# Two 16-head cross-attentions: the turned rounds of scores issued as two pairs of strips

## What was changed

Each round is issued as two pairs of strips: masks, three products and the shift of strips 0 and 1, then the same of strips 2 and 3. Each pair waits for the exponents of its own two banks of the round before. The matmuls are the same ones, in another order.

```diff
-                    if b or c:
-                        pe.wait_ge(p16_ok, NS * r)
-                    if n == 0:
-                        for g in range(NS):
-                            for i in range(TPB):
...
-                    for stationary, moving in ((HI, HI), (HI, LO), (LO, HI)):
-                        for g in range(NS):
-                            nc.tensor.matmul(bank[0:w, 4 + g, :], keys16[n][stationary][strip(g), b, at:at + w],
-                                             q16[moving][strip(g), b, :],
-                                             start=(n == 1 and stationary == moving), stop=False,
-                                             skip_group_check=True)
-                    for g in range(NS):
-                        nc.tensor.matmul(bank[0:w, 4 + g, :], shift_cols[strip(g), at:at + w],
-                                         shiftT[strip(g), b, 0:S], start=False, stop=True, skip_group_check=True)\
-                            .then_inc(sT16_in_psum, 1)
+                    for pair in range(NS // 2):
+                        strips = (2 * pair, 2 * pair + 1)
+                        if b or c:
+                            pe.wait_ge(p16_ok, NS * (r - 1) + 2 * pair + 2)
+                        if n == 0:
+                            for g in strips:
+                                for i in range(TPB):
...
+                        for stationary, moving in ((HI, HI), (HI, LO), (LO, HI)):
+                            for g in strips:
+                                nc.tensor.matmul(bank[0:w, 4 + g, :], keys16[n][stationary][strip(g), b, at:at + w],
+                                                 q16[moving][strip(g), b, :],
+                                                 start=(n == 1 and stationary == moving), stop=False,
+                                                 skip_group_check=True)
+                        for g in strips:
+                            nc.tensor.matmul(bank[0:w, 4 + g, :], shift_cols[strip(g), at:at + w],
+                                             shiftT[strip(g), b, 0:S], start=False, stop=True, skip_group_check=True)\
+                                .then_inc(sT16_in_psum, 1)
```

More of the change, by code:

```diff
@@ L1125, in scores_turned @@
-                    for stationary, moving in ((HI, HI), (HI, LO), (LO, HI)):
-                        for g in range(NS):
-                            nc.tensor.matmul(bank[0:w, 4 + g, :], keys16[n][stationary][strip(g), b, at:at + w],
-                                             q16[moving][strip(g), b, :],
-                                             start=(n == 1 and stationary == moving), stop=False,
-                                             skip_group_check=True)
-                    for g in range(NS):
-                        nc.tensor.matmul(bank[0:w, 4 + g, :], shift_cols[strip(g), at:at + w],
-                                         shiftT[strip(g), b, 0:S], start=False, stop=True, skip_group_check=True)\
-                            .then_inc(sT16_in_psum, 1)
+                    for pair in range(NS // 2):
[5 more added lines that the diff above has]
+                                for i in range(TPB):
+                                    first = RK * g + at
+                                    nc.tensor.matmul(bank[0:w, 4 + g, i * P:(i + 1) * P],
+                                                     mask_half[:, TPB * b + i, first:first + w], neg_huge[:],
+                                                     start=(i == 0), stop=False, skip_group_check=True)
+                        for stationary, moving in ((HI, HI), (HI, LO), (LO, HI)):
[8 more added lines that the diff above has]
+                                .then_inc(sT16_in_psum, 1)
```

## The computation

```python
def _L2_xattn_ref(q, k, v, mask, Wq, bq, Wk, bk, Wv, bv, Wo, bo):
    ...
    qh, kh, vh = (proj(q, Wq, bq), proj(k, Wk, bk), proj(v, Wv, bv))
    scores = jnp.einsum('bhqd,bhkd->bhqk', qh, kh) / math.sqrt(DH)
    scores = jnp.where(mask, -jnp.inf, scores)
    attn = jax.nn.softmax(scores, axis=-1)
    out = jnp.einsum('bhqk,bhkd->bhqd', attn, vh)
    out = out.transpose(0, 2, 1, 3).reshape(b, -1, D)
    return out @ Wo + bo
...
x = x + _L2_xattn_ref(_layernorm(x), ctx_1024, ctx_1024, mask_Bx16xSxS2_bk1, ...)
...
x = x + _L3_xattn_ref(_layernorm(x), ctx_1024, ctx_1024, ...)   # the same without a mask
```

## The kernel as it stood

| | before |
|---|---|
| time, median of 3 runs | 525.74 us (523.96 to 530.76) |
| profiled execution: its time, its span | 523.4 us, 521.7 us |
| TensorE busy | 448.0 us, 86% of the span |
| VectorE busy | 327.4 us, 63% |
| ScalarE busy | 240.4 us, 46% |
| share of the chain that ended last: TensorE, VectorE, ScalarE | 73%, 14%, 6% |
| mean granted clock of TensorE | 0.913 of full speed |

### Profiler output for the unedited kernel

One profiled execution on the slowest core, in us unless ns is written; L12 is line 12 of the kernel. 1 busy time (PEld: TensorE's weight loads), 2 busy tenths in 40 slices (PEclk: granted clock), 3 DMA queues, 4 the chain that ended last, 5 costly groups with the idle time before them and its releaser, 6 DMA issues.

```text
span 521.7 us, 8129 instructions
## 1 busy us (share of the span) xinstructions
PE 448.0 (86%) x2832; PEld 332.7 (64%) x2833; DVE 327.4 (63%) x763; ACT 240.4 (46%) x462; POOL 99.3 (19%) x154
## 2 busy tenths in 40 slices
PE   7879999999999999899999989897837889786095
PEld 4758988999999997689996654543404553332044
DVE  4657787777877776663355667413669731457984
ACT  2646767677776765444422030343162135215811
POOL 4350015303210000252407134000051100000000
PEclk9989999999999999999998789999976759789579
DMA  7779100000000000000000000000000000000001
GB/s 221 222 156 64 12 2 2 1 0 0 0 0 0 0 1 0 1 1 1 1 0 1 0 1 1 1 1 1 0 1 1 0 1 2 1 0 0 0 1 40
DMA packets 28157, 9.64 MB, mean 18 GB/s; under 512 B 17855, under 2 KB 26849, under 8 KB 28129
## 3 DMA queue, kind: packets, MB, share of 16 engines
q1 hardware_dynamic: 26876, 8.66, 10.1%
q10 hardware_dynamic: 1253, 0.61, 0.4%
HBM read 8.74 MB, written 0.52 MB: 18 GB/s over the span
## 4 chain that ended last, share of the span: by engine, by line
PE 73%; DVE 14%; ACT 6%; issue 3%; DMA 1%; POOL 1%; SPq 0%; DVEq 0%; ACTq 0%; POOLq 0%
PE bank L475 7%; PE bank L976 6%; PE bank L835 6%; PE bank L480 6%; PE bank L482 5%; PE bank L481 5%; PE bank L825 4%; PE bank L824 4%; PE bank L1097 4%; PE bank L856 3%; PE bank L1127 2%; PE bank L1301 2%; PE bank L1146 2%; DMA shared<-in_L_xattn_Wo 1%; PE bank L1149 1%
## 5 line engine op out<-in xcount | busy, mean ns | idle before, releaser
L1697 DVE TENSOR_TENSOR probT_lo<-bank,probT_hi 128x512 fp32r<-128x512 f32 (+1 forms) x80 | 55.1, 688 | 23.6 <-ACT probT_hi L1386 23.1
L1386 ACT ACTIVATE probT_hi<-bank 128x512 fp32r<-128x512 f32 (+1 forms) x80 | 47.5, 594 | 42.1 <-PE bank L835 41.9
L1690 DVE TENSOR_REDUCE neg_max<-bank 128x1 f32<-128x589 f32 x64 | 49.2, 768 | 17.9 <-PE bank L825 16.7
L475 PE MATMUL bank<-ones 128*128 128x512 f32 x86 | 53.3, 772 | 1.8 <-POOL ident L552 1.8
L626 POOL TENSOR_TENSOR rstd<-var_eps,minus_half 128x4 f32<-128x4 f32 x14 | 14.7, 1049 | 196.8 <-DVE var_eps L1631 196.8
L1377 ACT ACTIVATE shared<-bank,neg_max 128x589 f32<-128x589 f32 x64 | 48.0, 750 | 5.0 <-DVE neg_max L1690 4.9
L835 PE MATMUL bank<-ident,shared 128*128 128x128 f32 (+1 forms) x320 | 48.0, 272 | 0.4 <-ACT shared L1377 0.4
L835 PEld LDWEIGHTS bank<-ident,shared 128*128 128x128 f32 (+1 forms) x320 | 39.8, 142 | 2.7 <-ACT shared L1377 0.6
L475 PEld LDWEIGHTS bank<-ones 128*128 128x128 f32 x86 | 20.3, 250 | 23.6 <-issue 21.7
L1948 DVE TENSOR_REDUCE max<-bank 128x8 f32<-128x616 f32 x32 | 25.1, 798 | 14.4 <-PE bank L1097 13.9
L1870 DVE SCALAR_TENSOR_TENSOR x_residual<-bank,gate,x_residual 128x128 f32<-128x128 f32 x64 | 17.9, 344 | 24.0 <-PE bank L976 24.0
(11 more groups left out here) (372 smaller groups left out, 1075.0 us busy)
## 6 DMA issues: line engine op xcount, KB each, us to landing
shared<-in_mask_Bx16xSxS_bk SPq DMA_DIRECT2D x8, 154.0 KB, 8.1
shared<-in_L_xattn_Wkv SPq DMA_DIRECT2D x4, 256.0 KB, 6.2
w<-in_L_ffn_W SPq DMA_DIRECT2D x1, 1024.0 KB
shared<-in_L_xattn_Wq SPq DMA_DIRECT2D x2, 256.0 KB, 4.8
x_residual<-in_x ACTq DMA_DIRECT2D x2, 256.0 KB, 6.7
shared<-in_L_xattn_Wo SPq DMA_DIRECT2D x2, 256.0 KB, 7.6
out_x<-x_residual SPq DMA_DIRECT2D x1, 512.0 KB, 3.2
bo<-in_L_xattn_bo SPq DMA_DIRECT2D x3, 64.0 KB
```

Source lines behind the costliest of these rows:

```text
L475: nc.tensor.matmul(bank[:, at, :].rearrange("p (n m) -> p n m", n=4), ones[:], ones[:].unsqueeze(1).to_broadcast([P, 4, P]), start=True, s ...
L1386: nc.scalar.activation(probT[HI][0:n, SLOT[c], :], bank[0:n, PT_BANK[b][c], :], ACT.Copy)\
L1690: nc.vector.tensor_reduce(neg_max[:, b, i:i + 1], scores0(i), AX.X, ALU.max, negate=True)\
L1697: nc.vector.tensor_tensor(probT[LO][0:n, SLOT[c], :], bank[0:n, PT_BANK[b][c], :], probT[HI][0:n, SLOT[c], :].bitcast(F32), ALU.subtract). ...
```

## Forecast, written ahead of the run

Lost strip overlap on TensorE was taken to set the end in part, with VectorE and ScalarE hiding the rest: 3.0 + 1.0 + 1.0 + 1.0 = 6.0 us, to 531.7 us, between 527.5 and 537; within 2% 0.86.

## On the chip

New time over old: 1.0202, so slower.

| | before | after |
|---|---|---|
| time, median | 528.25 us (4 runs, 523.96 to 534.51) | 537.0 us (4 runs, 535.87 to 539.39) |
| ratio | | 1.0202, 95% interval 1.0152 to 1.0251 |
| profiled execution: its time, its span | 523.4 us, 521.7 us | 536.36 us, 534.6 us |
| TensorE busy | 448.0 us | 459.2 us |
| mean granted clock of TensorE | 0.913 | 0.904 |

The account below looks back on a forecast made before the run.

Parts of the forecast that it names:

- the old wait cost nothing: Before a round's masks or first product: idle time ends with the shift's copy, 0.7 us per group, never with an exponent.
- pairs overlap only two at a time, wherever they stand: In all twelve rounds: eight steps, 1.9 to 2.3 us in place of 1.1; +1.0 us each, 12 us of TensorE work.
- The 2.5 us for the second attention: Second attention: rounds 1 and 2 +1.0 us, half hidden by VectorE's maxima; round 3 +1.0; round 5 +0.5.
- 0.2 us per pair-step: Read from untouched scores: two strips took three products in 0.61 us with 308 columns, taken to show how pairs run.
- rounds 4 and 6 of the masked attention cost nothing: These rounds end in exponents, 2.06 us for four; the second pair comes while the first's exponents run, so about 0.
- rounds 1 to 3: Masked attention: these rounds lie in a chain that is all TensorE, so their lost overlap counts in full, +3.0 us.
- round 5: Masked attention: a VectorE chain runs beside this round, so it adds only +0.5 us.
- The way to the other side: Six masked rounds: first exponent 0.5 us earlier; if later products hide behind ScalarE and pairs overlap, up to 3 us back, 523 us.

## Review

### Why the prediction was right in direction and too small

The prediction said: the old wait cost nothing, so splitting it wins nothing; issuing strips in pairs loses overlap; 12 rounds lose 1.0 us each, of which 6.0 us set the end (3.5 us in the masked attention, 2.5 us in the other); 531.7 us, and between 527.5 and 537. Measured were 537.0 us, against 528.25 us for the kernel before: 8.75 us more, ratio 1.0202 (1.0152 to 1.0251). The direction was right; how pairs overlap was wrong, and so were the terms at which the rounds of the masked attention were put, which outweighed a loss foretold for the other attention that never came.

**The main cause.** In the masked attention each pair begins with its masks, matmuls over all 128 rows of the array. The masks of strips 2 and 3 now stand between the products of strips 0 and 1 and those of strips 2 and 3, and products on both sides of such an instruction don't overlap. Each pair's four products then take 1.1 us by themselves, as long as those of all four strips took together, and a round takes 3.38 us in place of 2.14 us. With the masks of both pairs put ahead of all products, and the pairs and both waits kept, a round took 2.14 us again and the kernel 530.42 us (529.1 us for the one before). With one 128-row matmul added between the pairs in the attention that has no masks, the kernel went from 529.53 to 544.24 us; with the same matmul ahead of the pairs it took 532.73 us. What was a round of 1.18 us in that attention became one of 2.39 us at full clock with the matmul between the pairs, and one of 1.28 us with it ahead of them, the added matmul counted in.

**That the old wait cost nothing: right.** Before and after, the only engine that ends idle time ahead of the masks or the first product of a round is ScalarE with its copy of the shift, 0.7 us for each attention; exponents never do.

**That pairs overlap only two at a time, wherever they stand: wrong, and this is the step that failed.** The 2.5 us for the second attention weren't there: its stage took 33.28 us before and 33.31 us after, and with the pairs in that attention alone the kernel took 529.53 us against 529.1 us (ratio 1.0008, 0.9951 to 1.0064). The order in the program is not the order of the strips on the array: strips 2 and 3 started their first product beside strips 0 and 1, without waiting for the six matmuls that stand ahead of theirs in the program. The scores from which I read "0.2 us per pair-step" have full-height masks on both sides of every pair in the masked attention; they showed a fenced pair, not a pair as such. That 1.0 us for a masked round came near the measured 1.2 us is luck to that extent: the pairs of these rounds happened to be fenced too. The Trainium skill, "TensorEngine Tiling (Array Packing)", section "Key Properties", says that tiles operate independently and that a change of tiling mode drains the engine; the runs agree with both, 0 us for pairs that stand next to each other and 1.2 us for a round with one full-height matmul between them. They don't tell a drain at the change of mode from a full-height matmul that only waits its turn on the rows of every strip; the times fit either.

**That rounds 4 and 6 of the masked attention cost nothing: wrong.** The reasoning looked at ScalarE's exponents and found them unmoved, which they nearly are. But the copies behind round 4 also wait for the averages that TensorE issues after that round. ScalarE there, before (timeline, start us, us, what):

```profile
345.76 2.06 ACT L1504 ACTIVATE hT<-bank 103x512 f32<-103x512 f32 x4 [3.72 <-PE bank L1132]
347.68 0.62 ACT L1508 ACTIVATE scratch<-bank 128x512 f32<-128x512 f32 x1
```

and after:

```profile
358.60 1.08 ACT L1506 ACTIVATE hT<-bank 103x512 f32<-103x512 f32 x2 [0.54 <-PE bank L1134]
360.48 0.60 ACT L1510 ACTIVATE scratch<-bank 128x512 f32<-128x512 f32 x1 [0.80 <-PE bank L1151]
```

Before, ScalarE's copy of the sums (L1508; L1510 in the kernel after) followed the last exponent at once. After, ScalarE stood idle 0.80 us until the averages (L1151) were done: ScalarE's slack was real, but the next thing on the path was TensorE's own work behind the round. From the round's first mask to the transposes of the sums it is 4.90 us before and 6.00 us after, +1.1 us. Round 6 gave +0.7 us (4.36 us to 5.07 us from its first mask to the last averages), as TensorE had waited there for the exponents before (0.33 us by the profile) and no longer did.

**The sizes.** Of the masked attention's terms, rounds 1 to 3 were put at 1.0 us each and measured about 1.2; round 5 at 0.5, measured 1.2; rounds 4 and 6 at 0, measured 1.1 and 0.7. Sum 3.5 us foretold, 6.7 us measured in the two profiled stages (37.08 to 43.77 us), both at full clock; with the 2.5 us foretold for the second attention and not found, 6.0 us foretold stand against 6.7 us in the stages. The missing 2 us of the medians fit a term that the prediction didn't have: in other executions the granted clock falls from 1.00 to 0.50 for a few us after TensorE's wait for the shift, and the stretch that holds the fall had 0.62 over 8.47 us with pairs, 0.78 over 7.68 us without. With pairs in the masked attention alone that stage took 46.96 us; with the masked attention as before and the same fall it took 38.64 us, a difference of 8.3 us. How often each execution has the fall isn't known (two of the changed kernel's four runs had a mean granted clock of 0.904 and took 536.36 and 535.87 us, two had 0.893 and took 539.39 and 537.63 us), so this last part is a fit and not shown.

**The way to the other side**, earlier first exponents that give back up to 3 us, didn't come. The first exponents did come earlier, in round 4 1.84 us behind the first mask in place of 2.30 us, but the later products did not hide behind ScalarE: TensorE's own sequence set the stage.

### What to carry to other kernels

In these runs matmuls on separate strips of rows could be issued in pairs of strips or all together at the same time, as long as nothing that uses all rows stood between them. One such matmul of 128 columns made the strips on its two sides run one after the other, and its price was the whole length of the strip products (1.1 us), not its own (0.15 to 0.19 us). So when a group is split for the sake of a finer wait, look first at what each part begins with, and put the full-height instructions of all parts together. And before a wait is split, look in the profile at whether it ever ends idle time: here it didn't.

When slack behind an engine is used to call a delay free, follow what else the next instruction waits for, up to work on the delayed engine itself.

### What the runs showed of the hardware

- Order on the array isn't order in the program, between different strips. In the second attention before the change, products of the turned round on strips 0 and 1 started at 422.17 us, ahead of score products on strips 2 and 3 that stand earlier in the program and started at 422.36 and 422.62 us:

```profile
422.17 0.63 PE L1127 MATMUL bank<-qT_hi,probT_hi 32*103 32x512 f32 x2
422.36 0.46 PE L1097 MATMUL bank<-probT_lo,qT_hi 32*128 32x308 f32 x2
422.60 0.63 PE L1127 MATMUL bank<-qT_lo,probT_hi 32*103 32x512 f32 x2
422.62 0.46 PE L1097 MATMUL bank<-probT_hi,qT_lo 32*128 32x308 f32 x2
```

- A single strip's four products take as long as four strips' (1.1 us at full clock, from 382.59 to 383.69 us with strips one at a time).
- With strips one at a time in the masked attention the granted clock stood near half for most of 50 us (0.56, 0.53) although TensorE was busy 93 to 100% of the time. With pairs, two stretches of the same stage with TensorE busy 87% and 94% were granted 1.00 and 0.99. Why the clock differs is open. The kernel lost 52.9 us, where the rounds alone account for 22 us at full clock (six times 5.8 - 2.14).
